# A decoder layer on one core: a new order of every engine's steps, with score and attention steps side by side

**Profiler page.** The page is one execution under the profiler, slowest core; times in us unless marked ns, Lnnn a source line. Parts: engine busy times, 40 slices in busy tenths (PEclk is TensorE's granted clock), DMA queues, the critical chain, the costliest instruction groups (busy, mean ns, idle before and its releaser), DMA issues. The chain is left out here.

```text
span 555.7 us, 22315 instructions
## 1 busy us (share of the span) xinstructions
PE 511.8 (92%) x8116; PEld 441.6 (79%) x8116; DVE 461.6 (83%) x2846; ACT 407.7 (73%) x1018; POOL 345.4 (62%) x353
## 2 busy tenths in 40 slices
PE   7555779999999999999999999999999999999983
PEld 5444568888888788888888889888888888888871
DVE  5999989998999989998999999979999988222226
ACT  3778999966867685787958788668778677575641
POOL 3567668975646446675467566546674758577581
PEclk9787999999999999999999999999999999999995
DMA  6753442001000100010100100010001000000001
GB/s 197 238 190 98 154 144 69 22 21 25 22 20 2 44 23 3 8 36 23 60 21 21 43 3 22 22 26 19 3 23 41 2 4 20 3 20 2 2 1 38
DMA packets 23773, 24.08 MB, mean 43 GB/s; under 512 B 2160, under 2 KB 20592, under 8 KB 23664
## 3 DMA queue, kind: packets, MB, share of 16 engines
q1 hardware_dynamic: 23664, 22.65, 13.6%
HBM read 18.32 MB, written 2.10 MB: 37 GB/s over the span
## 5 line engine op out<-in xcount | busy, mean ns | idle before, releaser
L601 POOL TENSOR_TENSOR h_lo<-h_raw,h_hi 128x512 f16<-128x512 f32 x128 | 148.0, 1165 | 108.3 <-ACT h_raw L760 107.5
L953 PE MATMUL ps_z<-x1t_hi,w_lo 128*128 128x256 f16 x512 | 139.8, 273 | 0.6 <-issue 0.2
L953 PE MATMUL ps_z<-x1t_hi,w_hi 128*128 128x256 f16 x512 | 139.6, 273 | 0.0
L953 PE MATMUL ps_z<-x1t_lo,w_hi 128*128 128x256 f16 x512 | 139.6, 273 | 0.0
L971 PE MATMUL ps_o<-w_hi,h_lo 128*128 128x256 f16 x508 | 138.5, 273 | 0.0
L971 PE MATMUL ps_o<-w_lo,h_hi 128*128 128x256 f16 x508 | 138.5, 273 | 0.0
L971 PE MATMUL ps_o<-w_hi,h_hi 128*128 128x256 f16 x508 | 138.5, 273 | 0.0
L1065 DVE MATCH_REPLACE8 taken<-next,taken 128x64 f32<-128x64 f32 (+4 forms) x480 | 110.6, 242 | 0.3
L756 ACT ACTIVATE h_hi<-ps_z 128x512 f16<-128x512 f32 x128 | 76.4, 596 | 44.1 <-PE ps_z L953 22.0
L622 POOL TENSOR_TENSOR acc<-go_sb,acc 128x512 f32<-128x512 f32 x55 | 70.2, 1276 | 31.1 <-ACT go_sb L770 29.3
L1060 DVE MAX8 next<-taken 128x8 f32<-128x64 f32 (+4 forms) x480 | 85.7, 244 | 0.3 <-issue 0.2
(11 more groups left out here) (162 smaller groups left out, 1014.8 us busy)
## 6 DMA issues: line engine op xcount, KB each, us to landing
w_raw<-in_w1t SPq DMA_DIRECT2D x8, 512.0 KB, 4.5
w_raw<-in_w2t SPq DMA_DIRECT2D x8, 512.0 KB, 5.4
v_pad<-v_sb SPq DMA_DIRECT2D x16, 136.0 KB, 3.0
xt_sb<-in_xt SPq DMA_DIRECT2D x8, 256.0 KB, 3.1
x_sb<-in_x SPq DMA_DIRECT2D x8, 256.0 KB, 3.2
xa_sb<-in_xt SPq DMA_DIRECT2D x7, 256.0 KB, 2.8
out<-out_sb SPq DMA_DIRECT2D x7, 256.0 KB, 2.1
ctx_sb<-in_ctx_w SPq DMA_DIRECT2D x8, 128.0 KB, 2.3
```

The costliest lines, as they stand in the source:

```text
L601: nc.gpsimd.tensor_tensor(h_lo[:, e % 2, 2 * z:2 * z + 2, :], h_raw[:, z, :, :], h_hi[:, e % 2, 2 * z:2 * z + 2, :], ALU.subtract)\
L953: last = pe.matmul(ps_z[z][:, d * UT:(d + 1) * UT], w[:, e, c, at:at + P], x[:, c, :], start=n == 0, stop=n == len(terms) - 1)
```

**Old kernel.**

| what | value |
|---|---|
| median of 3 runs | 559.22 us (557.24 to 560.79) |
| the profiled execution: time | 557.49 us |
| the profiled execution: span | 555.7 us |
| TensorE (PE) busy | 511.8 us, 92% |
| VectorE (DVE) busy | 461.6 us, 83% |
| ScalarE (ACT) busy | 407.7 us, 73% |
| GpSimd (POOL) busy | 345.4 us, 62% |
| TensorE busy, 0 to 14 us | 9.88 us |
| TensorE busy, 14 to 28 us | 7.80 us |
| TensorE busy, 28 to 42 us | 8.62 us |
| TensorE busy, 42 to 56 us | 8.39 us |
| TensorE busy, 56 to 70 us | 9.94 us |
| TensorE busy, 70 to 84 us | 11.25 us |
| TensorE busy, 84 to 98 us | 12.93 us |
| TensorE busy, 112 to 500 us | 86.66 of 88, 99.52, 99.35 and 99.62 of 100 us |
| TensorE busy, 530 to 542 us | 9.25 us |

**Task.**

```python
scores = jnp.einsum('bhqd,bhkd->bhqk', q, k) / math.sqrt(D_HEAD)
scores = jnp.where(causal, neg_inf, scores)
vals, idx = jax.lax.top_k(scores, K_S)
masked = jnp.put_along_axis(masked, idx, vals, axis=-1, inplace=False)
attn = jax.nn.softmax(masked, axis=-1)
out = jnp.einsum('bhqk,bhkd->bhqd', attn, v)
...
h = jax.nn.relu(jnp.einsum('edi,bsi->bsed', proj_in, x))
o = jnp.einsum('eid,bsed->bsei', proj_out, h)
return jnp.einsum('bsei,bse->bsi', o, gate)
...
xh = x @ H
xq = _quantize_activations(xh)
wq = _ternary_quantize_ste(weight)
return jnp.einsum('bsi,oi->bso', xq, wq)
...
x = _layernorm(x + attention(x))
x = _layernorm(x + experts(x))
x = _layernorm(x + ffn(x))
```

**Change tried.** Only the strings of `ORDER` are replaced. Each engine has the same steps in the same number, and the code of every step, its waits and its buffers are the same. In TensorE's string `scores attend` stands ten times where it stood twice. TensorE's part and the queue's (sp) are given whole, of the others the first lines.

```diff
 ORDER = {
     "pe": """
-        k q*2 k scores v scores k w_sum v turn_probs ffn_sum scores w_sum q turn_probs v w_sum k turn_probs
-        scores w_sum turn_probs k scores v turn_probs attend scores w_sum v turn_probs k turn_probs attend
-        turn_probs attend w_sum attend v scores turn_o turn_probs out_proj k turn_probs w_sum q scores
-        turn_probs turn_x1 turn_probs L1*2 v L1 q w_sum L1*2 L2*2 L1 k scores L2 turn_probs L2 attend L1*2
-        turn_probs L2*2 L1*2 L2*2 scores L2*2 turn_probs L1*2 attend L1 attend turn_probs L2*2 turn_probs attend
-        L1*2 turn_o scores L1 out_proj turn_probs L2*4 turn_x1 turn_probs scores turn_probs v L1*2 attend L1*2
-        L2*2 L1 L2 turn_probs L1*2 scores L1 L2 turn_x2 L2*2 turn_probs L1 hadamard L2*2 L1*2 turn_q4 turn_probs
-        L1 L2 q scores L1 attend L1 attend turn_probs L2 attend turn_probs scores turn_o L1 L2 out_proj L2 k L1
-        scores L2 turn_x1 turn_probs L2*2 L1 turn_probs attend L1 L2 L1*2 L2 L1*2 L2 turn_probs ffn scores L2
-        turn_probs L2 turn_probs L1*2 attend L1*2 attend L2*2 turn_probs scores turn_x2 L1*2 L2*4 scores L1*2
-        L2*2 turn_probs L1 turn_probs attend L1 turn_o turn_probs L2*2 turn_probs out_proj scores q L2*2 attend
-        turn_probs turn_x1 scores turn_probs hadamard turn_probs L1*2 q L1*2 L2 L1*2 turn_q4 L2*2 ffn L2 L1*2 L2
-        L1 L2*3 turn_x2 scores L1 attend turn_probs L1 attend turn_probs scores L1 attend L2 turn_o L1*2
-        out_proj L2*2 turn_probs L1 hadamard L2 L1 scores turn_x1 turn_probs L2*2 turn_q4 L2 L1 ffn L2 scores
-        attend L1*2 turn_probs L1*2 turn_probs L1 L2 turn_probs attend L2 turn_probs L2*2 turn_probs L1*2
-        turn_probs L1*2 scores turn_x2 L2*4 L1 turn_probs L2 attend L1 attend L1 scores turn_o L1 turn_probs L2
-        out_proj L2 L1 hadamard L2 scores L1 turn_x1 L2*2 attend turn_probs L2 turn_probs L2 q turn_probs L1*2
-        turn_probs L1*2 turn_q4 L1 ffn L2 scores L2*2 attend L1*2 attend turn_probs L1 turn_probs turn_x2 L2*3
-        L1 L2*2 scores attend L1*2 hadamard scores L1*2 L2 turn_o L2*3 turn_q4 L1 out_proj L1*2 L2*2 scores
-        turn_x1 L2 turn_probs L2 L1*2 ffn L1 turn_probs L1*2 turn_probs L1 L2 attend turn_probs L2 turn_probs
-        L2*2 L1 attend L1 L2 L1 L2 turn_x2 turn_probs L2*2 hadamard turn_probs L1 turn_probs L1 attend L1*2
-        turn_q4 L2 attend L1 turn_o L2*2 out_proj L1*2 ffn L2*2 turn_x1 L2 L1*2 L2 L1 L2 L1 L2 L1*2 L2*3 L1 L2
-        turn_x2 L2 L1*2 hadamard L1*2 L2 L1 turn_q4 L2*3 L1*2 L2*2 L1*2 L2 ffn L2*3 turn_x2*2 hadamard*2 turn_q4
-        ffn turn_q4 ffn
+        q k*2 scores q v scores w_sum k v scores ffn_sum w_sum q turn_probs*2 scores turn_probs w_sum v k
+        turn_probs w_sum scores k v turn_probs attend scores v turn_probs w_sum k turn_probs attend*2 turn_probs
+        w_sum attend v turn_o scores turn_probs out_proj w_sum k q turn_probs turn_x1 turn_probs scores L1*2 v
+        turn_probs L1 q L1 w_sum L1 L2 k L2 scores attend L1*2 L2 L1 L2 turn_probs attend L2*2 scores L1*2
+        turn_probs L2*2 L1 attend turn_probs L1*2 L2 turn_probs L2 attend L1*2 turn_o turn_probs L1 L2*2 scores
+        out_proj L2*2 turn_probs L2*2 turn_x1 turn_probs scores turn_probs L1*3 v L1 L2*2 scores L2 L1 attend
+        L1*2 L2 turn_x2 L1 L2 hadamard L1 L2 turn_probs L1 L2 turn_q4 scores q turn_probs L1 L2 attend L1
+        turn_probs L1 turn_probs scores attend L2*2 attend L1 turn_o turn_probs L2 out_proj L2 turn_probs k L1
+        scores L1 turn_probs L2 turn_x1 L2*3 L1*2 scores attend L1*2 ffn turn_probs L2*2 turn_probs attend L1 L2
+        turn_probs L1*2 L2*2 L1 scores attend L1*2 turn_probs L2*2 turn_probs L2 L1*2 scores turn_x2 L2*2
+        turn_probs L1 attend L1 scores turn_probs turn_o L2*2 out_proj L1 q L1 attend turn_probs L2*2 turn_x1
+        L2*2 L1 turn_probs L1 hadamard scores L1*2 q L1 turn_probs L2*2 turn_probs L2 L1*2 L2 turn_q4 scores ffn
+        L2*2 L1*2 turn_x2 L1 turn_probs L1 L2*2 attend L1 turn_probs L2*2 attend L1 scores attend L1 turn_o L1
+        turn_probs out_proj L2*2 hadamard L1 turn_probs scores turn_x1 L2*2 turn_probs L1*2 L2*2 turn_q4 L1*2
+        ffn L1 scores attend L2 turn_probs L2*2 L1*2 L2 turn_probs L1 turn_x2 L2*2 turn_probs scores attend L1*2
+        turn_probs L2*2 attend L1*2 L2 turn_probs scores attend L2 turn_probs turn_o L1 turn_probs L1 out_proj
+        L2*2 hadamard L1*2 L2 turn_x1 L2 scores attend L1*2 q turn_probs L2*2 turn_q4 turn_probs L1*2 L2*2 ffn
+        turn_probs scores L1 L2 turn_probs attend L1 L2 L1 turn_probs attend L1 turn_probs L2*2 scores attend
+        L1*2 turn_x2 L2 L1 hadamard L2 L1 turn_probs L2 turn_o L1 L2 scores out_proj L1 L2*2 L1 turn_probs L1
+        L2*2 scores turn_x1 L2*2 L1*2 turn_q4 turn_probs L1*2 L2*2 ffn L1*2 turn_probs L2 L1 L2 attend L1
+        turn_probs L1 turn_probs L2*2 attend L1 turn_x2 L1 L2 turn_probs hadamard turn_probs L2*2 attend L1
+        attend L1 turn_q4 L2 turn_o L2 out_proj L1 ffn L1 L2 L1 turn_x1 L2*2 L1*2 L2*3 L1*2 L2 L1*3 L2*2 L1 L2
+        L1*2 turn_x2 L2*3 L1*2 hadamard L2*2 L1*2 L2 turn_q4 L2 ffn L1*2 L2*4 turn_x2*2 hadamard*2 turn_q4 ffn
+        turn_q4 ffn
     """,
     "dve": """
-        gate_sums*2 first_max*2 select*2 w_scale select*5 keep select*2 ffn_ternary w_scale select*5 first_max
-        keep select*2 w_scale select*5 first_max keep select*2 w_scale select*5 first_max keep select normalise
-        w_scale first_max select*5 normalise select normalise w_scale normalise keep select*5 ln1_stats select*2
-        keep w_scale first_max select x1t_low first_max select*6 w_scale keep gate_scale select*7 keep normalise
...
+        gate_sums*2 first_max select*4 w_scale select*3 first_max keep select*3 w_scale ffn_ternary select*4
+        keep first_max select*2 w_scale select*5 first_max keep select*3 w_scale select*4 keep normalise
+        first_max select*2 w_scale select*3 normalise select normalise select normalise w_scale first_max keep
+        select*3 ln1_stats select*4 w_scale keep x1t_low first_max*2 select*6 w_scale select keep gate_scale
...
     """,
     "act": """
-        copy_q copy_k copy_q copy_k copy_scores copy_v copy_scores w1_squares w2_squares exp w2_high w1_high
-        copy_k ffn_abs w1_squares w2_squares copy_scores exp w1_high copy_v copy_probs w2_high w1_squares copy_q
-        copy_probs w2_squares copy_v w2_high w1_high copy_scores exp w2_squares w1_squares copy_probs copy_k
-        copy_probs w2_high w1_high copy_k copy_scores exp copy_v w2_squares w1_squares copy_scores copy_probs
...
+        copy_q copy_k copy_scores copy_k copy_q w1_squares copy_v copy_scores w2_squares exp w2_high copy_k
+        w1_high ffn_abs w1_squares w2_squares copy_scores copy_v exp w1_high copy_q w2_high copy_probs
+        w1_squares copy_probs w2_squares copy_scores w2_high w1_high copy_v exp w2_squares copy_probs w1_squares
+        copy_probs copy_k copy_scores copy_k w1_high exp copy_v w2_high w1_squares w2_squares copy_probs
...
     """,
     "pool": """
-        spread_q*4 w2_low w1_low x_plus_bo w1_low w2_low spread_q*3 w2_low w1_low spread_q w2_low w1_low*2
-        w2_low*2 w1_low x_plus_bo rstd1 spread_q*4 w2_low h_low*2 w1_low h_low*2 w2_low w1_low spread_q h_low*2
-        gated_add h_low gated_add h_low gated_add h_low*2 gated_add spread_q gated_add h_low*3 gated_add h_low*2
-        spread_q h_low x_plus_bo rstd1 gated_add*2 spread_q rstd2 h_low*4 gated_add h_low*4 gated_add*2 h_low
...
+        spread_q*4 w2_low w1_low spread_q w1_low w2_low*2 w1_low spread_q*2 x_plus_bo w1_low spread_q w2_low
+        w1_low w2_low*2 w1_low rstd1 spread_q w1_low spread_q h_low*2 w2_low spread_q*2 h_low*3 w2_low h_low
+        gated_add h_low*5 gated_add spread_q w1_low h_low gated_add*2 spread_q x_plus_bo h_low*4 rstd1
+        gated_add*3 h_low*2 spread_q h_low gated_add h_low rstd2 h_low*3 spread_q h_low*2 spread_q gated_add
...
     """,
     "sp": """
-        load_ctx load_wv load_xa load_w load_x load_ffn load_wo load_xt load_w load_xt move_v load_ctx load_xa
-        load_w load_x load_xt load_w load_xa load_w load_xa load_w load_xa load_w move_v load_w load_xa load_x
-        load_xt*2 load_xa load_ctx move_v load_x load_ctx load_xt move_v load_x store load_ctx move_v load_xt
-        load_x load_xt load_ctx store move_v load_x store load_ctx move_v load_x store move_v load_ctx store*5
+        load_ctx load_wv load_w load_xa load_ffn load_w load_wo load_xt*2 move_v load_xa load_w*2 load_x load_xt
+        load_xa load_w load_xa load_w load_xa load_w load_xa load_ctx load_x load_xt load_w move_v load_xa
+        load_x load_xt move_v load_ctx*2 move_v load_ctx move_v load_x store load_xt load_x load_xt load_ctx
+        load_x load_xt store move_v store move_v load_x load_ctx load_x load_ctx store move_v store*5
     """,
 }
 

```

(111 more changed lines are left out.)

**After the run.** The edit hardly moved the run time (-0.43%).

The changed kernel took 557.24 us (median of 20 runs), the kernel before 559.72 us (20 runs). The ratio is 0.9957, with a 95% interval of 0.9941 to 0.9973: 2.4 us or 0.4% faster. One disturbed run of each (764 and 1816 us) is left out of the ratio and of what follows.

The account below looks back on a forecast made before the run. The prediction took TensorE to bound the kernel; eight more pairs saving 1.5 us, and nothing from start or end, gave 559.2 - 1.5 = 557.7 us, range 551 to 564 us, with chance 0.70 for within 1%.

Parts of the forecast that it names:

- TensorE bounds the middle, so only gaps between matmuls can be gained: From 200 to 300 us TensorE is busy 99.52 of 100 us, so only time between matmuls can be gained.
- An entry costs 0.14 us, an exit the same: On TensorE, going into 32-wide tiles was priced at 0.14 us (0.58 against 0.44 us), and leaving them the same.
- Eight pairs, 1.5 us: Eight more score steps directly ahead of attention steps save at most 8 x 0.28 = 2.2 us, counted as 1.5 us.
- The rest brings nothing: First 98 us and after 530 us, with the rest of TensorE's 44 us idle: no gain expected on balance.
- The way to a slower end: Held-back scores starve VectorE, losing half a tile of its work once, 7.2 us: 564.9 us; chance of slower 0.12.

**Why the prediction came out as it did.**

The forecast was 557.7 us, 1.5 us less than the 559.2 us before, because eight more score steps stand directly ahead of an attention step. Measured were 557.24 us against 559.72 us, a ratio of 0.9957 (0.9941 to 0.9973).

**Main cause.** The gain comes from the new order of the steps behind about the first 100 us. With every engine's old order up to there and the new order for the rest the kernel took 556.18 us (ratio 0.9951), with the new start and the old rest 559.35 us (ratio 1.0004). In that rest TensorE, which sets the time there, loses 2.4 us less (9.1 against 11.5 us of a 390 us stretch, from the start times of its steps). By the traces half of it, 1.2 us, is entries into small tiles and exits: 41 entries instead of 48, and 7 exits into full-width transposes instead of 17. The other half are scattered waits that the new order avoids. Pulling the ten pairs of a score and an attention step apart by one L1 or L2 step each gave 558.17 us: at equal granted clock 1.6 us (standard error 0.3) more than the new order, as much as the whole change is worth there (1.3 us). The middle of its trace, from 111 to 501 us, has 1.1 us more of entries and exits and 1.0 us more of other waits. So that the order of the rest carries the gain is shown by runs; the split in halves is read from two traces, and no run separates the halves.

**TensorE bounds the middle, so only gaps between matmuls can be gained: right.** Its busy time from 111 to 501 us rose from 387.2 to 388.5 of 390 us.

**An entry costs 0.14 us, an exit the same: too dear.** The 0.14 us was the difference between 0.58 us (transposes, then scores) and 0.44 us (transposes, then a matmul). But those first transposes stood behind an attention step (in the trace at 301.6 us), so the difference held an exit as well. With an L1 step ahead of the transposes, the changed kernel has 0.53 us (319.31 to 319.84):

```profile
319.20 0.27 PE L954 MATMUL ps_z<-x1t_hi,w_hi 128*128 128x256 f16 x1
319.31 0.60 PE L913 MATMUL ps_pt<-ident,p_sb 128*128 128x128 f32 x4
319.84 0.86 PE L891 MATMUL ps_s<-kt_sb,q_spread 32*32 32x16 f32 x58
```

Over all steps of both traces an entry costs 0.09 us, and an exit behind a small-tile step 0.01 us before an L1 or L2 step and 0.055 us before transposes. A pair between L1 or L2 steps saves 0.10 us, not 0.28 us: from the last matmul ahead to the first behind are 1.84 us with the pair, and 1.94 us without it when the L1 step between is taken off.

**Eight pairs, 1.5 us: near the measured gain of 2.4 us with wrong factors.** Of TensorE's whole order nine entries are saved (61 to 52), worth 1.4 us with their exits by the traces, as transposes follow small-tile steps less often too. The 1.5 us had been 2.2 us cut down by a guess, so that they lie near this is luck.

**The rest brings nothing: missed, twice.** The start is slower: with the new start and the old rest the kernel needs 559.3 us at a clock of 0.972, the kernel before 558.4 us; with the old start and the new rest it needs 556.0 us, the changed kernel 557.1 us. So the new start costs about 1 us (0.9 and 1.1 us, standard errors 0.3 and 0.4). Its waits of TensorE are others (6.5 us busy from 28 to 42 us against 8.6 us before), but over the first 98 us TensorE is busy longer, 70.2 us against 68.8 us, not idle longer, and part of that is more time at 1.2 GHz in this profiled execution. What costs the 1 us at equal clock was not isolated. And the middle gains 1.2 us beyond the entries and exits, which the sum left out. The two misses nearly cancel, which is luck as well.

**The way to a slower end, VectorE starved by score steps that are held back: it did not happen in the change, but it is real.** With the pairs made by hand on TensorE alone the kernel took 569.51 us: from 111 to 501 us entries and exits cost 0.8 us less than before, but other gaps 10.8 us more. VectorE waited 13.9 us for attention results (before 7.7 us), and TensorE then for VectorE: in the one case followed in the trace it was an attention step held back that did the harm, by 3.15 us of an idle TensorE; score steps held back may have had a part too, as VectorE's waits for copied scores rose from 3.1 to 5.2 us. In the new order the other engines' steps are moved along with the pairs, which is the likely reason that it can have them; TensorE's new order beside the old strings of the other engines was not run.

The Trainium skill, page "TensorEngine Tiling (Array Packing)", section "Key Properties", says that a change of the tiling mode drains TensorE. This case's traces agree: 0.22 us for each further trip from small tiles to the full array and back. They also show that a score step (32 by 32) followed by an attention step (128 by 32) keeps its 0.97 us, as before a full-array step; only the entry of the second, 0.09 us, goes away.

**What to carry to other kernels.**

Where TensorE is busy 99% of the time, count how often its order goes from full-array to small-tile steps and back, and read the price from start times next to each other, from a place where only one such change lies between them. Do not pull steps together on one engine alone: check first who waits for the step that is moved, and move that engine's steps as well. Judge a change of a few tenths of a per cent by many runs at one granted clock, and by swapping halves of the order, not by two profiled spans.

**What the runs showed of the hardware.**

- Splitting an attention step with seven full-array matmuls costs 0.22 us per trip, twice the 0.10 us that a pair saves; 224 more trips made the kernel 52 us longer.
- The order of a pair matters. An attention step directly ahead of a score step took 0.82 us to the next start, against 0.67 us ahead of a matmul, 0.15 us more, where the entry that it takes out costs 0.09 us. So that pair saves nothing; four of the eight pairs made by hand in the old order were of this kind.
- A run is 3.0 us shorter for each 0.01 more of mean granted clock, and that clock varies between runs of one kernel from 0.966 to 0.982 (560.15 us at 0.967, 552.8 us at 0.982 for the changed kernel).
- TensorE's 1.4 us gap at the transposes of `o_sb` near 191 us has the releaser "issue" in the trace for 1.2 us of it, in the kernel before and with the new start and the old rest alike; it is the largest single part of what the new rest avoids. Why it stands there was not tried.
